# Window attention: one query projection for both channel halves, spread to its partition rows by six copies

## What was changed

The query weights are no longer doubled: one projection gives the queries of both halves, 64 rows each, for 128 partitions. ACT writes its high part to a new tile `q_hi` and DVE its low part to `q_lo`, on all 128 partitions. Six copies of 64 rows by 768 bytes take them to where they are read: ACT issues four (both halves of `q_hi` to `q1` and to `q_st`), behind its eviction of place 3, and SP issues two (both halves of `q_lo` to `q_st`). The groups become five: two of keys, one of queries, two of values; the value groups move up to places 3 and 4, and place 5 has none. `block_queries` on DVE and the row maxima on TensorE now wait for the six copies.

```diff
-            GK, GQ, GV, GL = 0, 2, 4, 6
+            GK, GQ, GV, GL = 0, 2, 3, 5
...
-                def copy_hi_queries(n, s):
-
-                    sp.wait_ge(s_hi, 6 * n + GQ + 2)
-                    sp.dma_start(q1[s % 2][0:PIX].rearrange("p i n -> p (i n)"),
-                                 q_st[s % 2][0:PIX].rearrange("p i n -> p (i n)")).then_inc(s_q1[s % 2], 16)
+                def spread_lo_queries(n, s):
+
+                    sp.wait_ge(s_lo, GL * n + GQ + 1)
+                    if past(n - 1):
+                        sp.wait_ge(s_qblk, n - 1)
+                    for hh in range(2):
+                        sp.dma_start(q_st[s % 2][PIX:P, hh], q_lo[s % 2][PIX * hh:PIX * hh + PIX]).then_inc(s_q1[s % 2], 16)
...
# PE, project
-                        tq, hh = (1, g - GK) if g < GQ else (0, g - GQ)
+                        tq, hh = (1, g - GK) if g < GQ else (0, 0)
...
# PE, unit
-                        project_free(n, w)
-                        project(n, s + 2, w)
+                        if w < GL:
+                            project_free(n, w)
+                            project(n, s + 2, w)
...
# ACT, hi_parts
-                        hh = g - GQ
-                        if past(6 * n - 6):
-                            act.wait_ge(s_p1, 6 * n - 6)
                         if past(n - 1):
-                            act.wait_ge(s_qblk, n - 1)
-                            act.wait_ge(s_q1[s % 2], 16 * (n // 2))
-                        act.activation(q_st[s % 2][:, hh], bank_[:, 0:UN], ACT.Copy, scale=QS).then_inc(s_hi, 1)
+                            act.wait_ge(s_q1[s % 2], 96 * (n // 2))
+                        act.activation(q_hi[s % 2][:], bank_[:, 0:UN], ACT.Copy, scale=QS).then_inc(s_hi, 1)
...
+                def spread_hi_queries(n, s):
+
+                    act.wait_ge(s_hi, GL * n + GQ + 1)
+                    if past(n - 1):
+                        act.wait_ge(s_qblk, n - 1)
+                        act.wait_ge(s_p1, 6 * n - 6)
+                    for hh in range(2):
+                        for dst in (q1, q_st):
+                            act.dma_start(dst[s % 2][0:PIX, hh],
+                                          q_hi[s % 2][PIX * hh:PIX * hh + PIX]).then_inc(s_q1[s % 2], 16)
...
# ACT, unit
-                        hi_parts(n, s + 2, w)
+                        if w < GL:
+                            hi_parts(n, s + 2, w)
+                        if w == GQ + 1:
+                            spread_hi_queries(n, s + 2)
                         weights(u, w)
...
# DVE, lo_parts
-                        q = q_st[s % 2][PIX:P, g - GQ, :]
-                        dve.scalar_tensor_tensor(out=q, in0=bank_[PIX:P, 0:UN], scalar=QS, in1=q, op0=ALU.mult,
-                                                 op1=ALU.subtract).then_inc(s_lo, 1)
+                        dve.scalar_tensor_tensor(out=q_lo[s % 2][:], in0=bank_[:, 0:UN], scalar=QS, in1=q_hi[s % 2][:],
+                                                 op0=ALU.mult, op1=ALU.subtract).then_inc(s_lo, 1)
...
# DVE, block_queries
-                    dve.wait_ge(s_lo, 6 * m + GQ + 2)
+                    dve.wait_ge(s_q1[s % 2], 96 * (m // 2 + 1))
...
# DVE, unit
-                        lo_parts(n, s + 2, w)
+                        if w < GL:
+                            lo_parts(n, s + 2, w)
```

More of the change, by code:

```diff
@@ L218, in woven, with weight_rows @@
                 return dst.rearrange("p (r d q) -> p r q d", r=4, d=DH)
+            def weight_rows(part, n, hh):
+                return [part[:, 0, 0, hh, :]] if n == QB else [part[:, 1, hh, dup, :] for dup in range(2)]
             def inner(part, i):
@@ L312, in _ @@
                     for hh in range(2):
-                        for dup in range(2):
-                            last = act.activation(woven(wqk_hi[:, n - QB, hh, dup, :]),
-                                                  head_cols(ps_t[n % 2][:, 0:P], hh), ACT.Copy, scale=WSCALE)
+                        for dst in weight_rows(wqk_hi, n, hh):
+                            last = act.activation(woven(dst), head_cols(ps_t[n % 2][:, 0:P], hh), ACT.Copy, scale=WSCALE)
                     last.then_inc(s_whi, 1)
@@ L432, in _ @@
                         for r in range(4):
-                            for dup in range(2):
+                            for lo, hi in zip(weight_rows(wqk_lo, n, hh), weight_rows(wqk_hi, n, hh)):
                                 last = dve.scalar_tensor_tensor(
-                                    out=woven(wqk_lo[:, n - QB, hh, dup, :])[:, r], in0=src[:, r], scalar=WSCALE,
-                                    in1=woven(wqk_hi[:, n - QB, hh, dup, :])[:, r], op0=ALU.mult, op1=ALU.subtract)
+                                    out=woven(lo)[:, r], in0=src[:, r], scalar=WSCALE,
+                                    in1=woven(hi)[:, r], op0=ALU.mult, op1=ALU.subtract)
                     last.then_inc(s_wlo, 1)
@@ L483, in build @@
             q_st = [tile(ctx, f"q_st{s}", [P, 2, UN], F16) for s in range(2)]
+            q_hi = [tile(ctx, f"q_hi{s}", [P, UN], F16) for s in range(2)]
+            q_lo = [tile(ctx, f"q_lo{s}", [P, UN], F16) for s in range(2)]
             k_hi = [tile(ctx, f"k_hi{s}", [P, 2, UN], F16) for s in range(2)]
@@ L512, in build @@
             s_kz = [sem(f"keys_of_one_group_copied{i}") for i in range(2)]
-            s_q1 = [sem(f"queries_hi_copied{i}") for i in range(2)]
+            s_q1 = [sem(f"queries_copied{i}") for i in range(2)]
             s_qblk = sem("queries_blocked")
@@ L584, in block_keys @@
                 def block_keys(n, s):
-                    sp.wait_ge(s_hi, 6 * n + GK + 2)
+                    sp.wait_ge(s_hi, GL * n + GK + 2)
                     for h in range(HALF):
@@ L593, in copy_keys @@
                 def copy_keys(m, s):
+                    sp.wait_ge(s_lo, GL * m + GK + 2)
                     if past(6 * m - 6):
@@ L625, in turn @@
                         copy_queries(u + 1, s + 1)
-                        copy_hi_queries(u + 2, s + 2)
+                        spread_lo_queries(u + 2, s + 2)
                         if s % 2 == 0:
@@ L631, in turn @@
                                 store_values(*before, 1, u)
-                            sp.wait_ge(s_proj, 7 * (u + 2))
+                            sp.wait_ge(s_proj, (GL + 1) * (u + 2))
                             load(2 * t + i + 2, i)
@@ L641, in _ @@
                 sp.wait_ge(s_blanked, BLANKED)
-                copy_hi_queries(0, 0)
+                spread_lo_queries(0, 0)
                 copy_keys(0, 0)
@@ L646, in _ @@
                 block_keys(1, 1)
-                copy_hi_queries(1, 1)
+                spread_lo_queries(1, 1)
                 for t in range(TURNS):
@@ L653, in _ @@
                     sp.wait_ge(s_kblk[i], 16 * HALF * (UNITS // 2 + 1))
-                    sp.wait_ge(s_q1[i], 16 * (UNITS // 2 + 1))
+                    sp.wait_ge(s_q1[i], 96 * (UNITS // 2 + 1))
                     sp.wait_ge(s_kz[i], 64 * (UNITS // 2 + 1 - i))
@@ L694, in project_free @@
                 def project_free(n, g):
-                    if past(6 * n + g):
-                        pe.wait_ge(s_lo, 6 * n + g)
+                    if past(GL * n + g):
+                        pe.wait_ge(s_lo, GL * n + g)
                 def local(n, s, taps):
@@ L714, in max_scores @@
                         pe.wait_ge(s_kblk[s % 2], 16 * HALF * (m // 2 + 1))
-                        pe.wait_ge(s_q1[s % 2], 16 * (m // 2 + 1))
+                        pe.wait_ge(s_q1[s % 2], 96 * (m // 2 + 1))
                     if w == 0:
@@ L764, in weigh @@
                     if w % 3 == 0:
-                        pe.wait_ge(s_lo, 6 * u + 6)
+                        pe.wait_ge(s_lo, GL * u + GL)
                         if past(2 * u + g - 1):
@@ L839, in hi_parts @@
                 def hi_parts(n, s, g):
-                    act.wait_ge(s_proj, 7 * n + g + 1)
+                    act.wait_ge(s_proj, (GL + 1) * n + g + 1)
                     bank_, k = ps_p, s % 4
@@ L884, in local_out @@
                 def local_out(t, n, s):
-                    act.wait_ge(s_proj, 7 * n + GL + 1)
+                    act.wait_ge(s_proj, (GL + 1) * n + GL + 1)
                     i = (s // 2) % 2
@@ L905, in _ @@
                         hi_parts(n, n, g)
+                    spread_hi_queries(n, n)
                     local_out(0, n, n)
@@ L930, in unit @@
                         pool.wait_ge(s_slab[((s + 3) // 2) % 2], 32 * (t + 1 + (s + 3) // 4))
-                    pool.wait_ge(s_proj, 7 * ahead - 8)
+                    pool.wait_ge(s_proj, (GL + 1) * (ahead - 2) + GL)
                     lo_weights(u, 0)
@@ L946, in _ @@
                     if n == 2:
-                        pool.wait_ge(s_proj, 7 * n - 8)
+                        pool.wait_ge(s_proj, (GL + 1) * (n - 2) + GL)
                     for part in range(2):
@@ L956, in lo_parts @@
                 def lo_parts(n, s, g):
```

(2 more changed lines are left out.)

## The computation

```python
# x: (4, 128, 96, 96); 16 heads of 8 channels, windows of 8 x 8 pixels
qkv = conv1x1(group_norm(x), w_qkv)                     # -> q, k, v: (windows, heads, 64, 8)
dots = einsum('wnid,wnjd->wnij', q, k) * 8 ** -0.5
attn = softmax(dots + bias[None], axis=-1)
out = einsum('wnij,wnjd->wnid', attn, v)
out = pool(out) + local                                 # local: 1x1 and 3x3 convolutions of the input
x = x + conv1x1(depthwise8x8(out))
x = x + second_layer(group_norm(x))                     # 3x3 convolutions and a 1x1
```

## Baseline

| | before |
|---|---|
| time, median of 3 | 2914.09 us (2912.13 to 2915.05) |
| the profiled execution | 2915.34 us, span 2913.5 us |
| PE (TensorE) busy | 2606.8 us, 89% |
| DVE busy | 1980.6 us, 68% |
| ACT busy | 1582.1 us, 54% |
| POOL busy | 950.5 us, 33% |
| 800 to 1400 us: PE busy | 596.25 of 600 us |
| 800 to 1400 us: DVE, ACT busy | 416.17, 376.94 us |
| 800 to 1400 us: granted clock, DMA share | 1.00, 0.46 |

### Its profile

The page is one execution under the profiler, slowest core; times in us unless marked ns, Lnnn a source line. Parts: engine busy times, 40 slices in busy tenths (PEclk is TensorE's granted clock), DMA queues, the critical chain, the costliest instruction groups (busy, mean ns, idle before and its releaser), DMA issues. The chain is left out here.

```text
span 2913.5 us, 88767 instructions
## 1 busy us (share of the span) xinstructions
PE 2606.8 (89%) x36631; PEld 1598.8 (55%) x36631; DVE 1980.6 (68%) x3330; ACT 1582.1 (54%) x2916; POOL 950.5 (33%) x890
## 2 busy tenths in 40 slices
PE   1039999999999999999999999959999966999999
PEld 1015666666666666666666666634444433555555
DVE  5746766677667666676676667769999947556441
ACT  3525666666666666666666666645555534344331
POOL 2014444444444444444444444432322221000000
PEclk9999999999999999999999999979999986999999
DMA  7843444444444444444444444476777743343411
GB/s 243 294 140 94 112 110 110 109 109 109 110 114 113 117 119 110 109 109 110 113 114 110 110 108 109 109 164 168 184 174 182 177 143 131 103 131 95 139 44 47
DMA packets 288482, 371.24 MB, mean 127 GB/s; under 512 B 177888, under 2 KB 254624, under 8 KB 287072
## 3 DMA queue, kind: packets, MB, share of 16 engines
q1 hardware_dynamic: 283152, 362.25, 47.3%
q10 hardware_dynamic: 4560, 2.48, 0.4%
q0 software_dynamic: 384, 1.00, 0.1%
HBM read 140.88 MB, written 100.59 MB: 83 GB/s over the span
## 5 line engine op out<-in xcount | busy, mean ns | idle before, releaser
L924 POOL TENSOR_TENSOR p_lo<-p,p_hi 128x512 f16<-128x512 f32 x576 | 679.3, 1179 | 950.6 <-ACT p_hi L871 710.1
L870 ACT ACTIVATE p<-ps 128x512 f32<-128x512 f32 x576 | 343.9, 597 | 134.1 <-PE ps L756 131.5
L991 DVE TENSOR_REDUCE mx<-ps 128x8 f32<-128x512 f32 x582 | 392.5, 689 | 16.9 <-PE ps L725 7.8
L871 ACT ACTIVATE p_hi<-ps 128x512 f16<-128x512 f32 x576 | 341.0, 592 | 0.0
L971 DVE TENSOR_TENSOR v_lo<-ps_p,v_hi 64x192 f16<-64x192 f32 x392 | 146.5, 374 | 258.0 <-ACT v_hi L860 253.0
L668 PE MATMUL ps_l<-slab_hi,wl_hi 128*128 128x384 f16 x882 | 301.6, 342 | 0.0
L1475 PE MATMUL ps_c<-z_hi,w_hi 128*128 128x384 f16 (+1 forms) x864 | 282.8, 327 | 11.6 <-DVE z_lo L1667 11.6
L670 PE MATMUL ps_l<-slab_hi,wl_lo 128*128 128x384 f16 x882 | 292.9, 332 | 0.0
L669 PE MATMUL ps_l<-slab_lo,wl_hi 128*128 128x384 f16 x882 | 292.9, 332 | 0.0
L1477 PE MATMUL ps_c<-z_hi,w_lo 128*128 128x384 f16 (+1 forms) x864 | 282.3, 327 | 0.0
L1476 PE MATMUL ps_c<-z_lo,w_hi 128*128 128x384 f16 (+1 forms) x864 | 282.2, 327 | 0.0
(11 more groups left out here) (182 smaller groups left out, 5737.9 us busy)
## 6 DMA issues: line engine op xcount, KB each, us to landing
qblk<-qblk SPq DMA_DIRECT2D x194, 384.0 KB, 5.2
kz_hi<-k_hi SPq DMA_DIRECT2D x194, 96.0 KB, 2.6
xb<-in_x SPq DMA_DIRECT2D x4, 4608.0 KB, 15.1
local_d<-loc SPq DMA_DIRECT2D x48, 384.0 KB, 5.5
attn_d<-o_t SPq DMA_DIRECT2D x48, 384.0 KB, 4.8
o_in<-attn_d SPq DMA_DIRECT2D x128, 144.0 KB, 4.1
l_in<-local_d SPq DMA_DIRECT2D x128, 144.0 KB, 3.9
taps<-in_bands SPq DMA_DIRECT2D x32, 576.0 KB, 5.4
```

Source lines behind the costliest of these rows:

```text
L870: act.activation(p32[w % SLOTS][:], ps_2[w % 2][:], ACT.Exp)
L871: act.activation(p_hi[w % SLOTS][:], ps_2[w % 2][:], ACT.Exp).then_inc(s_exp, 1)
L924: pool.tensor_tensor(p_lo[w % SLOTS][:], p32[w % SLOTS][:], p_hi[w % SLOTS][:], ALU.subtract).then_inc(s_plo, 1)
L991: dve.tensor_reduce(mx[:, w * HALF:(w + 1) * HALF], ps_1[w % 2][:].rearrange("p (h j) -> p h j", h=HALF), AX.X, ALU.max).then_inc(s_max, 1)
```

## Timing with the edit

The kernel now needs 9.4% more time.

The changed kernel takes 3187.62 us (median of 4 runs, 3176.14 to 3196.79) against 2914.02 us before: a ratio of 1.094, 95% interval 1.091 to 1.0969. It is 274 us slower, far above the predicted 2974 us and outside the range.

The account below looks back on a forecast made before the run. TensorE was taken to set the time in the attention stage; its saved 0.49 us a unit becomes waiting, and a loss of 96 x 0.62, 60 us, on 2914.02 us gives 2974 us, range 2915 to 3060.

Parts of the forecast that it names:

- The removed projection saves 0.49 us a unit: Attention stage, TensorE: dropping one query projection frees about 0.49 us a unit, which turns into more waiting for DVE's row maximum.
- the possible 47: Attention stage, TensorE: the 0.49 us a unit of removed matmuls, 47 us in all if the saving stays.
- ACT's issues push its evictions late: ACT, each unit: four copy issues behind the first value eviction make the next value eviction 0.6 us late; TensorE pays.
- the second value eviction and the row maximum: Delay path: late value eviction, then DVE's low part of the values and last row maximum, so 0.6 us falls on TensorE.
- Above some 2 us of hold a microsecond costs a microsecond, below it nothing: ACT, each unit: if issues cost under about 2.0 us, or hide in its waits, no eviction is late.
- Four issues hold ACT for 2.64 us: ACT's queue, each unit: four issues take 2.64 us, as four of the same form did at the kernel's start.
- The prediction's own rule: Attention stage, 96 units: ACT's issue time beyond about 2.0 us a unit delays TensorE; forecast 96 x 0.62, 60 us.
- The contention: Attention stage: SP's issues in the same microseconds could lengthen ACT's four issues; no size of its own given.
- 0.62 us was predicted: Attention stage: the loss per unit, 96 x 0.62 being 60 us in all.
- 2867 us if ACT's issues hide: Other side: ACT's issues under about 2.0 us a unit or hidden, 47 us stays saved; 0.20 for faster by over 0.2%.

## Afterwards

### Why the direction was right and the size wrong

The main cause of the 274 us is that ACT issues four copies a unit at a place where its next evictions are on TensorE's path. With these four issues left out, and all else as changed, the kernel took 2892.55 us; with them 3187.62 us. Four idle copies, issued by ACT at that place in the kernel before the change, made it 174 us slower on their own, and with all six copies issued by SP the changed kernel took 2977.87 us. Below, the hold is the time from the start of the first of ACT's four issues in a unit to the end of the last.

- The removed projection saves 0.49 us a unit, which becomes waiting for DVE's last row maximum. Right in the main, but not because ACT was late, as the prediction had it. Without ACT's copies the kernel gained 20.6 us of the possible 47, 0.2 us a unit, and TensorE waited 0.91 us a unit for that reduction, against 0.2 us before.
- ACT's issues push its evictions late, and TensorE pays. Right in direction, wrong in the path. The prediction sent the delay through the second value eviction and the row maximum; the trace shows TensorE stopped one step earlier and harder, by the output eviction (2.04 us a unit), whose bank its next scores need. The wait for the row maximum behind it, 1.07 us, is hardly longer than the 0.91 us without ACT's copies.
- Above some 2 us of hold a microsecond costs a microsecond, below it nothing. This came out, at the full clock: a unit with a hold of 2.62 us took 18.11 us, one with 3.43 us 18.92 us, against 17.66 us before. With two of the four issues left, units with a hold of up to 1.87 us took at most 17.47 us, and the whole kernel, at a mean hold of 1.49 us, 5.7 us more than with none. That the 2 us fitted is partly luck, as it was worked out along the wrong path and with the two exponentials and the output eviction laid end to end (1.53 us). They overlap: from the first exponential to the next value eviction passed 1.19 us in the changed kernel (1213.47 to 1214.66).
- Four issues hold ACT for 2.64 us. This is the step that failed. The figure was read from copies of the same size at the start of the kernel, where ACT issued alone in those microseconds. In the attention stage the four held it 4.12 us a unit, and up to 5.93 in single units. The larger part of the excess goes with SP's two copies of 384 KB, issued within about a microsecond of ACT's first: with only SP's order swapped, so that these come after its small ones, the hold was 3.04 us and the time 3013.60 us. What stretched the rest is not shown. The prediction's own rule gives 3012 us for a hold of 3.04 us (2974 and 96 x 0.40), though that this fits so closely is luck, as the clock fell in some units of that run too; for 4.12 us it gives 3116 us (2974 and 96 x 1.48), already outside the range. The contention was named in the prediction as what could lengthen the issues, but it got no price of its own, and the range ended at 3060 us. The trace of before held the warning: right behind the same large copies, SP's one query copy of 96 KB took 3.15 us to issue in one unit and 1.36 us in another, against 0.48 to 0.60 us for most key copies of that size (`kz_hi`). SP's timeline in the kernel before (start, us):

```profile
1188.04 1.17 SPq L581 DMA_DIRECT2D qblk<-qblk  x2
1189.25 3.15 SPq L607 DMA_DIRECT2D q<-q_st  x1
...
1205.69 1.17 SPq L581 DMA_DIRECT2D qblk<-qblk  x2
1206.91 1.36 SPq L607 DMA_DIRECT2D q<-q_st  x1
1211.54 0.48 SPq L599 DMA_DIRECT2D kz_hi<-k_hi  x1
```

- The clock was not in the sum at all. Most units with a hold of up to 3.76 us kept the granted clock of 1.00; all 11 with 4.53 us or more fell to 0.79 to 0.92. In one of these TensorE stood still for 3.04 us and then ran at half clock, 0.53 instead of 0.33 us for the same matmul. In the mean of 14 units the lower clock took 0.91 us a unit, beside 2.06 us for the hold itself: together 2.97 us, where 0.62 us was predicted. By an estimate, 96 x 0.91 is 87 us; with the 3116 us above that makes 3203 us, against 3187.62 measured.
- The way to a faster kernel, 2867 us if ACT's issues hide, does not exist in full: even without them the time was 2892.55 us. Nor does SP have room: with all six copies issued by SP it issued back to back, and the kernel took 2977.87 us.

Why the long holds come in every second unit or so stays open; no run took that apart. In the changed kernel 10 of 11 holds above 4 us fell on the units in which SP also stores the attention output, but in the timelines looked at it issues those stores only after the hold is over.

### What to carry to other kernels

Price a DMA issue from the place where it will stand, not from a quiet stretch: look at what the other issuing engine has in flight in those microseconds, and at how long small issues behind large copies already take there. On an engine that also evicts, compare the time its queue is held by issues with the slack to its next eviction that another engine waits for. Here a hold within the slack of some 2 us was nearly free, beyond it every microsecond counted, and stalls of the tensor engine cost clock on top. Where the copies must stay, moving the other engine's large copies behind them was the cheap remedy here: two swapped lines took back 174 us of 274, though the kernel stayed 3.6% slower than before.

### What the runs showed of the hardware

One issue of a 48 KB copy by ACT took between 0.47 and 3.52 us. In 29 units of the changed kernel the first of the four took 0.47 us each time, beside SP's issues of the 12 KB key copies, while the fourth, behind SP's two 384 KB copies, took 0.66 to 3.52 us. With the large copies issued after ACT's four, the mean hold fell from 4.12 to 3.04 us, but single issues still took up to 2.22 us. The Trainium skill, Perfetto Trace Analysis, section DMA Instruction — HWDGE (DVE, Sync), says that such a row covers the wait for exclusive use of the descriptor generator as well as the generation, and that the issuing sequencer goes on only at its end. The trace agrees with the last part, as ACT's next exponential began at 1213.47 us, 0.12 us after the end of an issue of 3.50 us; no run shows what share of the 3.50 us was that wait.

The page DMA: Bandwidth & Descriptors of the Trainium skill, section Issuing engines are not separate DMA queues, says that the time to start a DMA is usually small beside the DMA itself. Here it was not always: the issue just named took 3.50 us, and the median of these copies from issue to landing is 4.4 us in this view of the changed kernel's DMA issues (KB each, us to landing).

```profile
q<-q_hi ACTq DMA_DIRECT2D x196, 48.0 KB, 2.9
...
q_st<-q_hi ACTq DMA_DIRECT2D x196, 48.0 KB, 4.4
```

TensorE's granted clock was 1.00 from 1200.00 to 1207.60, ahead of its stop of 3.04 us, and 0.50 from 1215.00 to 1223.50, the lower of its two levels (1.2 GHz), although it was busy throughout this stretch.
